# The second tile's feed-forward with tokens on partitions, in a transformer block on eight cores

### What does this kernel compute?

```python
def reference(x, w_qkv, w_out, g1, b1n, w1, b1, g2, b2n, w2, b2):
    x = x + attention(layernorm(x), w_qkv, w_out)       # 16 heads of 64, causal mask
    h = layer_norm(x, g1, b1n)                          # over 128 values
    h = einsum('bsd,hd->bsh', h, ternary_quant(w1)) + b1    # 512 hidden values
    h = gelu(h, approximate=False)
    h = layer_norm(h, g2, b2n)                          # over 512 values
    return x + einsum('bsh,dh->bsd', h, ternary_quant(w2)) + b2

def ternary_quant(w):
    scale = 1.0 / clip(mean(abs(w)), 1e-05)
    return clip(round(w * scale), -1.0, 1.0) / scale
```

### What was edited?

The first tile keeps its method. For the second tile the x1 is only centred before the transpose (no wait for the reciprocal root), and the transposed values, times the gain, are split in two parts that sum to the float32 value (stored as fp32r). Each part is the stationary operand of one matmul with the whole ternary matrix (512 columns), so that the hidden values stand with tokens on partitions. The layer norm's shift goes through the same matrix by two matmuls of its own, ahead of time, and is added to the bias row, which the input array "columns" now carries for every partition (512 more columns). VectorE scales the hidden values by the reciprocal root and adds that row, in two halves; ScalarE's gelu runs in two operations of 256 columns; bn_stats and bn_aggr give the variance; four TensorE transposes and two ScalarE copies turn the gelu for the last matmul. The order of calls at the end changes too: VectorE's `centre_w2` now comes ahead of the last output copies, and the split of the shift stands in VectorE's last attention step. The diff below is cut to its core: declarations are left out, and so is what only loses its tile index.

```diff
+            def gelu_rows(n):
+                act.wait_ge(gelu_in_ready, n + 1)
+                part = slice(n * HID // 2, (n + 1) * HID // 2)
+                nc.scalar.activation(g_rows[:, part], gelu_in[:, part], ACT.Gelu).then_inc(gelu_rows_done, 1)
+            def turned_copy(n):
+                act.wait_ge(g_turned, n + 1)
+                nc.scalar.copy(g_colsT[:, 2 * n:2 * n + 2].rearrange("p c t -> p (c t)"), ps_gT[n]).then_inc(g_turned_ready, 1)
...
-            gelu(0)
-            gelu(1)
+            gelu_columns()
+            for n in range(2):
+                gelu_rows(n)
+            for n in range(2):
+                turned_copy(n)
...
+            def centre_h():
+                nc.vector.tensor_scalar(hn[:, 1], ps_x1[1], mv2[:, 1, 0:1], None, ALU.subtract).then_inc(h_normed, 1)
+            def split_h():
+                dve.wait_ge(hT_made, 2)
+                nc.vector.tensor_scalar(hT_hi[:], ps_hT[1], gc1[:, 0:1], None, ALU.mult).then_inc(hT_split, 1)
+                dve.wait_ge(hT_split, 1)
+                nc.vector.scalar_tensor_tensor(out=hT_lo[:], in0=ps_hT[1], scalar=gc1[:, 0:1], in1=hT_hi[:].bitcast(F32),
+                                               op0=ALU.mult, op1=ALU.subtract).then_inc(hT_split, 1)
+            def split_shift():
+                nc.vector.tensor_scalar(shift_hi[:], ones[:], gc1[:, 1:2], None, ALU.mult).then_inc(shift_split, 1)
+                dve.wait_ge(shift_split, 1)
+                nc.vector.scalar_tensor_tensor(out=shift_lo[:], in0=ones[:], scalar=gc1[:, 1:2],
+                                               in1=shift_hi[:].bitcast(F32), op0=ALU.mult,
+                                               op1=ALU.subtract).then_inc(shift_split, 1)
+            def add_up_shift():
+                dve.wait_ge(up_shift_made, 1)
+                nc.vector.tensor_tensor(up_shift[:], ps_shift, b1_row, ALU.add).then_inc(up_shift_ready, 1)
+            def scale_up(n):
+                part = slice(n * HID // 2, (n + 1) * HID // 2)
+                if n == 0:
+                    dve.wait_ge(up_rows_made, 1)
+                    dve.wait_ge(r2_ready, 2)
+                    dve.wait_ge(up_shift_ready, 1)
+                nc.vector.scalar_tensor_tensor(out=gelu_in[:, part], in0=ps_up_rows[:, part], scalar=r2[:, 1:2],
+                                               in1=up_shift[:, part], op0=ALU.mult, op1=ALU.add).then_inc(gelu_in_ready, 1)
+            def row_stats(n):
+                dve.wait_ge(gelu_rows_done, n + 1)
+                nc.vector.bn_stats(stats3[:, n], g_rows[:, n * HID // 2:(n + 1) * HID // 2]).then_inc(ln3_step, 1)
+            def row_variance():
+                dve.wait_ge(ln3_step, 2)
+                nc.vector.bn_aggr(mv3[:], stats3[:]).then_inc(ln3_step, 1)
+                dve.wait_ge(ln3_step, 3)
+                nc.vector.tensor_scalar(var3[:, 1:2], mv3[:, 1:2], float(HID * HID), LN_EPS * HID * HID, ALU.mult,
+                                        ALU.add).then_inc(var3_ready, 1)
...
+                if i == STEPS - 1:
+                    split_shift()
             end_normalise(STEPS - 1)
-            affine_h(0)
+            affine_h()
+            centre_w2()
             sum_bias()
             for s in range(STEPS - PV_LAG, STEPS):
                 out_copy(s)
-            centre_w2()
+            add_up_shift()
             ln2(1)
             ln2_end(1)
+            centre_h()
             residual(0)
-            norm_h(1)
-            affine_h(1)
+            split_h()
             residual(1)
-            ln3(0)
+            column_variance()
+            for n in range(2):
+                scale_up(n)
             output(0)
-            ln3(1)
+            for n in range(2):
+                row_stats(n)
+            row_variance()
             output(1)
...
+            def up_shifts():
+                pe.wait_ge(tern_ready[0], 1)
+                pe.wait_ge(shift_split, 2)
+                pe.wait_ge(probsT_ready, key_tiles(STEPS - 1))
+                nc.tensor.matmul(ps_shift, shift_hi[:], tern[:, 0], start=True, stop=False)
+                nc.tensor.matmul(ps_shift, shift_lo[:], tern[:, 0], start=False, stop=True).then_inc(up_shift_made, 1)
+            def up_rows():
+                pe.wait_ge(probsT_ready, key_tiles(STEPS))
+                for n, half in enumerate((hT_hi, hT_lo)):
+                    pe.wait_ge(hT_split, n + 1)
+                    last = nc.tensor.matmul(ps_up_rows, half[:], tern[:, 0], start=n == 0, stop=n == 1)
+                last.then_inc(up_rows_made, 1)
+            def turn_gelu(n):
+                pe.wait_ge(gelu_rows_done, n + 1)
+                pe.wait_ge(outT_ready, STEPS)
+                for c in range(2):
+                    chunk = (2 * n + c) * P
+                    last = nc.tensor.transpose(ps_gT[n][:, c * P:(c + 1) * P], g_rows[:, chunk:chunk + P], ident[:])
+                last.then_inc(g_turned, 1)
...
             weigh_values(STEPS - 3)
-            up(0, (0,))
+            up_shifts()
             weigh_values(STEPS - 2)
             weigh_values(STEPS - 1)
             project_out(STEPS - 3)
-            up(0, (1,))
+            up_columns((0,))
             project_out(STEPS - 2)
             project_out(STEPS - 1)
-            up(0, (2, 3))
-            gram(0, (0, 1, 2))
+            up_columns((1, 2, 3))
+            gram((0, 1))
             transpose_h(1)
-            gram(0, (3,))
+            gram((2, 3))
+            up_rows()
             down(0, (0, 1, 2))
-            up(1, range(HC))
+            turn_gelu(0)
             down(0, (3,))
-            gram(1, range(HC))
+            turn_gelu(1)
             down(1, range(HC))
```

More of the change, by code:

```diff
@@ L96, in build_block @@
         wf_sb = sb("wf_sb", [P, 2, HID])
-        col_sb = sb("col_sb", [P, 2 + 3 * HC + E])
+        col_sb = sb("col_sb", [P, 2 + 3 * HC + E + HID])
         abs_sum = sb("abs_sum", [P, 2])
@@ L102, in build_block @@
         minus = sb("minus", [P, 2, HID])
-        tern = sb("tern", [P, 2, HID])
+        tern = sb("tern", [P, 2, HID], F32R)
         gc1 = sb("gc1", [P, 2])
@@ L117, in build_block @@
         hn = sb("hn", [P, QT, E])
[L118 to L122, removed]
+        h0T = sb("h0T", [P, P])
+        gT = sb("gT", [P, HC, P + 2])
+        sum_sq = sb("sum_sq", [P, 1])
+        sq_sum = sb("sq_sum", [P, 1])
+        diagonal = sb("diagonal", [P, P])
+        shift_hi = sb("shift_hi", [P, P], F32R)
+        shift_lo = sb("shift_lo", [P, P], F32R)
+        up_shift = sb("up_shift", [P, HID])
+        hT_hi = sb("hT_hi", [P, P], F32R)
+        hT_lo = sb("hT_lo", [P, P], F32R)
+        gelu_in = sb("gelu_in", [P, HID])
+        g_rows = sb("g_rows", [P, HID])
+        g_colsT = sb("g_colsT", [P, HC, P])
+        stats3 = sb("stats3", [P, 2, 6])
+        mv3 = sb("mv3", [P, 2])
         var3 = sb("var3", [P, QT])
@@ L128, in build_block @@
         b1 = col_sb[:, 2 + 2 * HC:2 + 3 * HC]
-        b2_row = col_sb[:, 2 + 3 * HC:]
+        b2_row = col_sb[:, 2 + 3 * HC:2 + 3 * HC + E]
+        b1_row = col_sb[:, 2 + 3 * HC + E:]
         bank = [ctx.enter_context(nc.psum_tensor(f"bank{i}", [P, 512], F32)) for i in range(8)]
@@ L143, in build_block @@
         ps_hT = [bank[7][:, P:2 * P], bank[5][:, 0:P]]
-        ps_up = [[bank[2][:, c * P:(c + 1) * P] for c in range(HC)], [bank[n][:, P:2 * P] for n in (1, 4, 5, 3)]]
-        ps_gram = [bank[0][:, 0:P + 2], bank[2][:, 0:P + 2]]
+        ps_up = [bank[2][:, c * P:(c + 1) * P] for c in range(HC)]
+        ps_up_rows = bank[1][:]
+        ps_shift = bank[0][:]
+        ps_gT = [bank[2][:, 0:2 * P], bank[4][:, 0:2 * P]]
+        ps_gram = bank[0][:, 0:P + 2]
         ps_down = [bank[6][:, 0:E], bank[7][:, 0:E]]
@@ L213, in build_block @@
         x_bias_ready = sem("x_bias_ready")
+        shift_split = sem("shift_split")
+        up_shift_made = sem("up_shift_made")
+        up_shift_ready = sem("up_shift_ready")
+        hT_split = sem("hT_split")
+        up_rows_made = sem("up_rows_made")
+        gelu_in_ready = sem("gelu_in_ready")
+        gelu_rows_done = sem("gelu_rows_done")
+        g_turned = sem("g_turned")
+        g_turned_ready = sem("g_turned_ready")
+        ln3_step = sem("ln3_step")
         sq_ready = sem("sq_ready")
@@ L300, in w2_gains @@
                 pool.wait_ge(gain_ready, 1)
-                nc.gpsimd.tensor_tensor(w2_gain[:], tern[:, 1].rearrange("p (c e) -> p c e", c=HC),
+                nc.gpsimd.tensor_tensor(w2_gain[:], tern[:, 1].bitcast(F32).rearrange("p (c e) -> p c e", c=HC),
                                         gc2[:, 0].unsqueeze(2).to_broadcast([P, HC, E]), ALU.mult).then_inc(w2_gained, 1)
@@ L382, in probsT_copy, with gelu_columns @@
                     nc.scalar.copy(probsT[:, s, cols], ps_T[s][:, cols]).then_inc(probsT_ready, 1)
-            def gelu(f):
+            def gelu_columns():
+                act.wait_ge(up_made, HC)
                 for c in range(HC):
```

(77 more changed lines are left out.)

### Where does the old version spend its time?

One profiled execution on the slowest core, in us unless ns is written; L12 is line 12 of the kernel. 1 busy time (PEld: TensorE's weight loads), 2 busy tenths in 40 slices (PEclk: granted clock), 3 DMA queues, 4 the chain that ended last, 5 costly groups with the idle time before them and its releaser, 6 DMA issues.

```text
span 56.3 us, 1241 instructions; the slowest of 8 cores (55.9 to 56.3 us)
## 1 busy us (share of the span) xinstructions
PE 48.6 (86%) x400; PEld 38.8 (69%) x400; DVE 39.0 (69%) x167; ACT 35.9 (64%) x118; POOL 30.8 (55%) x47
## 2 busy tenths in 40 slices
PE   0999597779999999999979699999979999699900
PEld 0996495549696968888757477767757869589900
DVE  0014957766899979594999927989997848663520
ACT  4401519897998876959468677988388692808000
POOL 5924512229998594969199996496084400303030
PEclk9999999999999999999999999999999999999997
DMA  0589799992000000000000000000000000000101
GB/s 0 127 117 199 153 327 313 322 338 104 9 0 0 6 12 0 6 0 0 0 0 0 12 0 0 0 0 0 0 0 0 0 12 0 0 0 0 47 0 47
DMA packets 1573, 3.02 MB, mean 54 GB/s; under 512 B 160, under 2 KB 1056, under 8 KB 1568
## 3 DMA queue, kind: packets, MB, share of 16 engines
q1 hardware_dynamic: 1568, 2.96, 19.3%
HBM read 2.83 MB, written 0.13 MB: 53 GB/s over the span
## 4 chain that ended last, share of the span: by engine, by line
PE 55%; DVE 17%; POOL 9%; DMA 6%; issue 5%; ACT 3%; POOLq 1%; DVEq 0%
PE bank L727 10%; PE bank L745 10%; PE bank L759 9%; DMA x_sb<-x 6%; PE bank L780 5%; POOL probs L288 4%; DVE probs L475 4%; POOL qk_whole L294 3%; PE bank L699 2%; PE bank L709 2%; PE bank L700 2%; PE bank L701 2%; PE bank L807 2%; DVE tern L542 2%; PE bank L710 2%
## 5 line engine op out<-in xcount | busy, mean ns | idle before, releaser
L288 POOL TENSOR_TENSOR probs<-probs,inv_total 128x512 f32<-128x512 f32 (+1 forms) x15 | 13.2, 884 | 9.4 <-DVE inv_total L482 9.4
L374 ACT ACTIVATE probs<-probs,neg_max 128x256 f32<-128x256 f32 (+1 forms) x32 | 14.6, 457 | 4.9 <-DVE neg_max L475 4.9
L475 DVE CUSTOM_DVE_ANT_0 probs<-bank,mask 128x256 f32<-128x256 f32 (+1 forms) x32 | 10.1, 352 | 4.3 <-PE bank L727 4.1
L382 ACT COPY probsT<-bank 128x256 f32<-128x256 f32 x24 | 8.0, 370 | 2.1 <-PE bank L745 1.7
L745 PE MATMUL bank<-ident,probs 128*128 128x128 f32 x48 | 8.5, 289 | 0.5 <-POOL probs L288 0.5
L759 PE MATMUL bank<-probsT,v_sb 128*64 128x128 f32 x96 | 8.6, 288 | 0.3 <-ACT probsT L382 0.3
L745 PEld LDWEIGHTS bank<-ident,probs 128*128 128x128 f32 x48 | 5.1, 140 | 3.0 <-issue 1.9
L759 PEld LDWEIGHTS bank<-probsT,v_sb 128*64 128x64 f32 x96 | 5.0, 135 | 2.2 <-issue 0.5
L374 ACT ACTIVATION_READ_ACCUMULATOR probs<-probs,neg_max 128x1 f32 x32 | 6.1, 191 | 0.0
L780 PE MATMUL bank<-wo_sb,outT 128*128 128x128 f32 x32 | 6.1, 278 | 0.0
L829 PE MATMUL bank<-ident 128*128 128x128 f32 x24 | 4.7, 359 | 1.6 <-POOL ident L256 1.5
(11 more groups left out here) (102 smaller groups left out, 101.4 us busy)
## 6 DMA issues: line engine op xcount, KB each, us to landing
w_sb<-w_qkv SPq DMA_DIRECT2D x1, 768.0 KB, 9.4
wo_sb<-w_out SPq DMA_DIRECT2D x1, 512.0 KB, 10.2
wf_sb<-w_ffn SPq DMA_DIRECT2D x1, 512.0 KB, 11.0
w_sb<-w_qkv SPq DMA_DIRECT2D x2, 192.0 KB, 4.2
w_sb<-w_qkv SPq DMA_DIRECT2D x1, 384.0 KB, 6.2
x_sb<-x SPq DMA_DIRECT2D x1, 128.0 KB, 3.1
out<-y SPq DMA_DIRECT2D x2, 64.0 KB, 1.5
col_sb<-columns SPq DMA_DIRECT2D x1, 71.0 KB, 10.4
```

What stands on the lines that cost most here:

```text
L288: nc.gpsimd.tensor_tensor(p_, p_, inv_total[:, s].unsqueeze(2).to_broadcast([P, 2, keys(s)]), ALU.mult).then_inc(probs_ready, 1)
L374: nc.scalar.activation(p_, p_, ACT.Exp, bias=neg_max[:, s, h:h + 1], scale=-1.0, accum_out=total[:, s, h:h + 1]).then_inc(exp_done, 1)
L382: nc.scalar.copy(probsT[:, s, cols], ps_T[s][:, cols]).then_inc(probsT_ready, 1)
L475: nc.vector.tensor_tensor_reduce(out=probs[:, s, h, 0:k], in0=ps_score[s][h][:, 0:k], in1=mask[:, 2 * P - k:], scale=1.0, scalar=MASKED, o ...
```

### How long did it take before?

| | us |
|---|---|
| device time, median of 3 runs (58.86 to 59.13) | 58.91 |
| device time of the profiled execution | 58.37 |
| its span on the slowest core | 56.3 |
| TensorE busy in the span | 48.6 |
| VectorE busy | 39.0 |
| ScalarE busy | 35.9 |
| GpSimd busy | 30.8 |

### What was expected?

Bound: the chain of waits through the second tile's feed-forward. Transpose 0.3 us later plus chain 0.4 longer (5.0 against 4.57) makes 0.7, less 0.1 for overlap: 59.5 us, 8 times in 10 between 58.9 and 60.1.

### Faster or slower?

The kernel now needs 3.1% more time.

The kernel takes 60.51 us (median of 4 runs, 60.38 to 61.41) against 58.88 us before (median of 4): the ratio is 1.0314, 95% interval 1.0269 to 1.0359. It is slower, as forecast, but by 1.6 us by the medians (their quotient is 1.028), or 1.85 by the ratio (3.14% of 58.88), where 0.6 was forecast, and outside the range. One of the four runs, 61.41, was in a slower state, with a lower granted clock on two cores; the other three lie between 60.38 and 60.52.

A forecast was written before the change was run, and what follows sets the result against it.

The forecast's parts named there:

- the split's cost of 0.4 us: VectorE, ahead of the last probabilities' normalising: two operations of about 0.28 us cost 0.4 net, which TensorE passes on.
- the first output's 0.35: VectorE's chain in the second tile's feed-forward: the first output, after the two scalings and before the two bn_stats, takes 0.35 us.
- What bounds the end: Last microseconds: no engine is full; one chain of waits through the second tile's feed-forward, 4.57 us from transpose to last output.
- The up matmul that moves behind the output projections: TensorE, ahead of gelu: one up matmul more stands there, about 0.2 us.
- gain 0.3 by waiting for two gram matmuls instead of three: Second tile's transpose on TensorE: it waits for two gram matmuls instead of three, 0.3 us less.
- leaving out the power: Ahead of the second tile's transpose: centring needs no power, yet the transpose still starts about 0.3 us later, at 49.7.
- 5.0 less 0.45: VectorE's chain from the second tile's transpose to its last output, 5.0 us, without the 0.45 to its first operation.
- the two scalings: VectorE's chain in the second tile's feed-forward: two scalings of 256 columns at 0.42 us each.
- the two bn_stats: VectorE's chain, after the first output: two bn_stats at about 0.42 us, an estimate from the 256-column row.
- The other branch ends at about the same time: Beside VectorE's chain at the end: two gelus, transposes, copies and the last matmuls end at about the same time.
- The strongest way to the other side: Shift's split hides in VectorE's wait for exponentials; transpose, not needing the power, goes at 49.1, giving back 0.6 us: 58.9.

### Why was the prediction right in direction and wrong in size?

The main cause of the loss is the order in which the new calls were queued. With two calls moved (the split of the shift behind the last normalising, the first tile's fourth down matmul ahead of the transposes of the gelu) and all the new work kept, the kernel took 59.11 us, a ratio of 1.0087 (1.0056 to 1.0118), where the change as made has 1.0314 (1.0269 to 1.0359). The rest is a chain about half a microsecond longer. Three terms of the forecast's sum failed: the split's cost of 0.4 us, which was 0.80; the first output's 0.35, which left out a wait of 0.91; and the two matmuls of the shift, 0.23, which the sum did not have.

- **What bounds the end** was read rightly: a chain of waits through the second tile's feed-forward. From the mask of the last attention step to the second output it is 11.04 us before and 12.99 after on the slowest cores.
- **The shift's split ahead of the last normalising, forecast at 0.4 us, cost 0.80.** That it stands on the path was right; the term was mis-sized. Its two operations were priced at about 0.28 us each, from a mask operation that reads PSUM (285 ns). Their operands lie in SBUF, and the first ran beside GpSimd's multiplication: 0.67 us, ending 0.08 us after GpSimd. With the split moved to where GpSimd is idle, the same operation took 0.28 us; the 0.39 between the two is about the whole miss. The kernel before had shown this price, in an operation of the same shape from SBUF:

```profile
34.14 0.61 POOL L288 TENSOR_TENSOR probs<-probs,inv_total 128x256 f32<-128x256 f32 x1
34.20 0.63 DVE L551 TENSOR_SCALAR shift_sum<-tern,gc 128x128 f32<-128x128 f32 x1
```

  It takes 0.63 us, and ends 0.08 us after GpSimd's. "SBUF — State Buffer" in the Trainium skill (section "Who interferes with whom") says that VectorE and GpSimd share one pair of SBUF ports, and that of two instructions that need it the later waits for the whole of the first; the ends 0.08 to 0.14 us behind GpSimd's agree.
- **The two matmuls of the shift were left out of the sum.** They take the place of one up matmul on TensorE's path; the stretch from the last step's first reciprocal to the second tile's statistics grew from 3.78 to 4.01 us, 0.23. This is read from the trace and was not tried alone.
- **The up matmul that moves behind the output projections** was forecast to cost 0.2, and did: from the second tile's statistics to the start of the first tile's gelu it is 0.45 us before and 0.67 after. The transpose was forecast to gain 0.3 by waiting for two gram matmuls instead of three. From that start to the first operation on the transposed x1 it is 1.82 us before and 1.34 after, 0.48 gained. One of gelu's four pieces, which pace the gram matmuls, takes 0.29 us (1.14 for four). About 0.15 more seems to come from leaving out the power, which the forecast put at nothing (not tried alone): in the kernel before, the transpose's weight load waited last for the normalised x1, and that for the power.

```profile
48.96 0.41 DVE L584 TENSOR_SCALAR hn<-bank,mv,r 128x128 f32<-128x128 f32 x1 [0.47 <-POOL r L314]
49.42 0.14 PEld L798 LDWEIGHTS bank<-ident,hn 128*128 128x128 f32 x1 [0.15 <-DVE hn L584]
```

  With x1 only centred, it is there 0.7 us before TensorE comes to the transpose.
- **From the first operation on the transposed x1 to the second output, 5.0 less 0.45, or 4.55 us, was forecast, and 5.31 measured.** The VectorE terms held: the two scalings 0.88 for 0.84, the two bn_stats 0.74 for 0.84; all of the stretch but the wait is 4.40 (5.31 less 0.91). What failed is the step "the first output 0.35": it waited 0.91 us, because the fourth down matmul of the first tile is queued behind two transposes that wait for the second tile's gelu, and the statistics of the second tile are queued behind that output. With that matmul ahead of the transposes the whole chain was 0.65 us shorter (12.34 for 12.99), and this stretch 4.66 us, near the 4.55.
- **"The other branch ends at about the same time"** held only after that move. As made, the last down matmuls ended at 55.42 us and the second output started at 56.20. With the move the down matmuls end 0.13 us after GpSimd's power, the second output waits for them, and so 0.65 came back and not 0.91.
- **The strongest way to the other side** (no slower at all) had the split hide in VectorE's wait for the exponentials. It did not: the reciprocal came 0.80 us later.

The forecast 0.6 us is near what the change costs with both calls moved (0.53 on the chain, 0.9% of the time), but that is luck: it held 0.4 for the split, which the layout does not need ahead of the normalising, and left out the shift's matmuls and the output's wait.

Moving the split far ahead, into a wait of over 1 us in the ninth step, was no good place either: beside GpSimd its operations took 1.06 and 1.03 us, and the path from the first mask to the last step's grew from 32.76 to 33.14 us on the fastest cores. The time was 60.44 us, no gain that can be told from the change as made. The longer load of the bias row showed no cost: without it the two moves had a ratio of 1.0074 against 1.0087.

What the remaining 0.53 us are (11.57 less 11.04) is read from the trace of the kernel with both calls moved and was not tried alone: 0.26 up to the second tile's statistics, where the shift's matmuls stand (4.90 against 4.64 from the mask), and 0.52 from the first operation on the transposed x1 to the second output (4.65 against 4.13), less 0.25 gained between the two (2.02 against 2.27).

### What carries over to other kernels?

When calls are added to engines that work strictly in order, go through each queue and ask of every call what it will wait for and who stands behind it: here two such places, a matmul of the finished tile behind a transpose of the unfinished one and the split ahead of the normalising, cost 1.42 us of the chain, and the rest of the change 0.53. Price an operation by a row with the same operands in the same memory and the same neighbour at work, not only the same shape; a short wait is no free place for VectorE work on SBUF while GpSimd is busy.

### What did the runs show of the hardware?

- One VectorE operation, 128x128 from SBUF with a scalar from memory, took 0.28 us with GpSimd idle, 0.67 beside a GpSimd multiplication of 0.61 and 1.06 beside the second of two that took 2.67 together. The second operation of the split, with two SBUF inputs, took 0.35 with GpSimd idle and 1.03 beside it. Each slowed one ended 0.08 to 0.14 us after the GpSimd operation. "GPSIMD Engine Reference" in the Trainium skill (section "Specifications") names two kinds of VectorE instruction as the ones that contend, those in a 2-port mode and those with two SBUF inputs. The second operation is of the second kind and agrees; in which mode the first ran, no run shows.
- From the last mask to the second output, the eight cores of a run agree within 0.02 us, while they reach that mask up to 1.2 us apart (42.03 to 43.21 after). A difference of 0.6 us that the time of four runs hid was plain in each core's chain.
